# Pausing the weight loads during the state products, and spreading the sums over the down weights: a fused state-space, attention and quantised FFN kernel

## The chip, the cores and the metric

The kernel runs on all eight cores of one Trainium2 chip. Each core computes one of the eight batch entries; the cores exchange nothing. The metric is the device time in microseconds (us) of the slowest core, and lower is better.

## The reference, cut to what matters

```python
h = tok_ref(log_dt, B_ri, inv_A_real, A_imag, x, 512)   # (8, 192, 512): S4D kernel rows
h = concatenate([h, txt], axis=1)                       # (8, 320, 512)
h = h + attn_ref(layernorm(h), Wq, Wk, Wv, Wo, bo)      # 32 heads of 16, 8 key/value heads
h = h + ffn_ref(layernorm(h), w_gate, w_up, w_down)     # hidden width 2048

# tok_ref
C = B * x * (exp(dtA) - 1) / A
K = 2 * einsum('chn,hnl->chl', C, exp(dtA * l)).real    # l = 0..511

# ffn_ref: every linear layer quantises weights and activations
scale = mean(abs(w)) + 1e-5;  wq = clip(round(w / scale), -1, 1)
s = max(abs(x), -1) / 127 + 1e-5;  xq = clip(round(x / s), -128, 127)
y = einsum('bsi,oi->bso', xq, wq) * s * scale
out = qlinear(silu(qlinear(x, w_gate)) * qlinear(x, w_up), w_down)
```

A weight matrix can be rounded only when the sum of its absolute values over all of its elements is known.

## The kernel before, in words

The program is written by hand for each engine; there is no planner. Each engine runs its own list in order, and semaphores join the lists.

**Loads.** All large transfers are issued by SyncE (SP), in the order of its list. The three FFN weights are four pieces of 1 MB each. The slots `raw_slot[0..3]` take the gate pieces, and later the down pieces; `raw_slot[4..7]` take the up pieces. The list before is: parameters, constants, gate, text, `wk`, `wq`, `wv`, the four up pieces, `wo`, the bias, then (after the state tables, `s_a2` and `s_bd`) `spreads`, then the four down pieces. A down piece waits until the gate piece in its slot has been rounded (`s_gp`, `s_w1[0]`). Behind these, SP issues the small transfers of the attention (`stack`, `shifts`).

**State products.** TensorE makes the S4D kernel in eight chunks (line 428, 576 very small matmuls, each with a weight load). VectorE makes the factors of a chunk (`state_factor`, line 293, two per chunk), and GpSimd the powers in time (line 1058). For the chunks 3 to 6 (`SUMMED`) GpSimd also adds the two factors (line 1064), so that TensorE needs half of the matmuls. `s_k` counts the finished chunks. After chunk 4, TensorE adds up the gate totals over the partitions. Then follow transposes (line 438), projections (line 445), and the splits of keys and queries into three bf16 parts: `part1` on ScalarE (line 869), `rest1` on VectorE (line 1299), `part2` on ScalarE (line 873), `part3` on VectorE (line 1303).

**Attention.** 40 steps r make the rows of maxima (lines 514 and 1317); 10 steps behind them (`LAG`), 40 units n = r - 10 make the scores (lines 548 and 552) and their exponentials (line 929, two per unit on ScalarE). A pair p of key/value heads has ten units. Weighted values (lines 570 and 573) are made in the units 6 to 11, 16 to 21, 26 to 31 and behind them. Some units later, TensorE turns the outputs by token (`by_token`, line 585), VectorE normalises them (`normalise`, lines 1338 and 1340, counted by `s_no`), TensorE turns them back (`turn_outputs`, line 594), and VectorE keeps them (line 1347). At every fifth step TensorE transposes the maxima of group g (line 533) and VectorE makes the shifts (lines 1324 and 1326).

**Sums and rounding of weights.** `abs_sum` (line 810, ScalarE) sums a whole piece of gate or up; `down_abs_sum` (line 819, ScalarE) sums a quarter of a piece of down, 16 in all. Six of these lie ahead of the attention, and one in each of the units 2 to 11. `totals` (VectorE), `total` (TensorE, line 402) and `scales` (VectorE) turn the sums into a scale; for the down weights at group `SCALE_DOWN - 1` of the maxima. Then GpSimd rounds: gate at line 1069, up at line 1085, down at line 1090 (four pieces of 128x2048, float32 to int16, as soon as `s_ws` is 3). The clips to -1..1 (line 1247, int16 to bf16) all run on VectorE, behind its last shifts:

```python
pieces_left = [(m, r) for m in range(3) for r in range(PIECES)]
for p, pieces in ((2, pieces_left[:TAIL_CLIPS]), (3, pieces_left[TAIL_CLIPS:])):
    for piece in pieces:
        clip_weights(*piece)
    normalise(p)
```

So four gate clips stand ahead of `normalise(2)`, and the clips of up and down ahead of `normalise(3)`. TensorE's `turn_outputs(2)` stands at the end of unit 35, and all later units are behind it in its list.

Of the kernel before, what the change touches and what calls it, by code (L numbers as in the profile page):

```python
# [27 lines left out]
CHUNKS = HG // CH  # L28
# [34 lines left out]

PROJECT_UNITS = ((30, 0, 0), (32, 1, 0), (33, 0, 1), (34, 1, 1), (37, 0, 2))
RESIDUAL_UNIT = 42
SCALE_DOWN = 5
DOWN_ORDER = (1, 2, 0, 3)
ABS_PARTS = 4

ABS_EARLY = (4, 6)  # L70
VALUES_AT = 12
TAIL_CLIPS = 4
TOK = ((0, 128), (NH, 128), (128, 64))
# [12 lines left out]
PIECES = 4  # L86
# [36 lines left out]
def program(nc, I, out):  # L123
    ctx = ExitStack()
    with ctx:
# [21 lines left out]
        bias = sb("out_bias", [128, L])  # L147
# [182 lines left out]
        with nc.Block() as block:  # L330
            @block.sync
            def _(sp):
# [8 lines left out]
                sp.dma_start(wq, I["wq"]).then_inc(s_wqkv, 16)  # L341
                sp.dma_start(wv, I["wv"]).then_inc(s_wqkv, 16)
                for r in range(PIECES):
                    sp.dma_start(raw_slot[4 + r], I["w_up"][r]).then_inc(s_raw[4 + r], 16)
                sp.dma_start(wo, I["wo"]).then_inc(s_wo, 16)
                sp.dma_start(bias[:], I["bo"]).then_inc(s_bo, 16)
                sp.wait_ge(s_a2, 1)
                sp.wait_ge(s_bd, 2)
                sp.dma_start(spreads, I["spreads"]).then_inc(s_sel, 16)

                def load_down(r):

                    if r == 0:
                        sp.wait_ge(s_w1[0], 1)
                    else:
                        sp.wait_ge(s_gp, r)
                    sp.dma_start(raw_slot[r], I["w_down"][r]).then_inc(s_raw[r], 16)
# [13 lines left out]

                for r in DOWN_ORDER:
                    load_down(r)
                for part in range(3):
                    stack(2, part)
                shifts(0)
# [18 lines left out]
            def _(pe):  # L395
# [3 lines left out]
                def total(m0, m1, to):  # L399

                    pe.wait_ge(s_tot, m1)
                    mm(to[:, m0:m1], ones[:], tot[:, m0:m1], start=True, stop=True).then_inc(s_pt, 1)
# [51 lines left out]

                pe.wait_ge(s_h0, 2)
                project(2, TEXT)
                pe.wait_ge(s_ws, 1)
                total(1, 2, bank[6])

                pe.wait_ge(s_xb, 1)  # L460
                for c in range(FC):
# [4 lines left out]
                    ins = tr(bank[7][:, 64 * c:64 * c + 64], xb[0:64, 1, 128 * c:128 * c + 128], ident[0:64, 0:64])  # L466
                ins.then_inc(s_xp, 1)
                project(3, TEXT)
                pe.wait_ge(s_xT, 3)
                project(0, STATE).then_inc(s_pj, 1)  # L470
                project(1, STATE).then_inc(s_pj, 1)
# [292 lines left out]
            def _(act):  # L764
# [39 lines left out]
                def abs_sum(m, r, junk):  # L804

                    slot = 4 * m + r
                    act.wait_ge(s_raw[slot], 16)
                    if m == 1 and r:
                        act.wait_ge(s_abs, (1, PIECES + 1, PIECES + 2)[r - 1])
                    A(junk, raw_slot[slot], ACT.Abs, accum_out=acc[:, m, r:r + 1]).then_inc(s_abs, 1)  # L810

                def down_abs_sum(k):
# [8 lines left out]
                def down_abs_sums(k):  # L821
                    for i in range(*k):
                        down_abs_sum(i)

                def round_weights(m, r):

                    act.wait_ge(s_ws, m + 1)
                    act.wait_ge(s_abs, 2 * PIECES)
                    A(q_piece[m][r].bitcast(I16), raw_slot[4 * (m % 2) + r], ACT.Copy, scale=inv[:, m:m + 1]).then_inc(s_w1[m], 1)

                for r in range(PIECES):
# [9 lines left out]
                abs_sum(1, 2, q_piece[2][3])  # L841
                act.wait_ge(s_k, 4)
                copy_kernel(nc.scalar.copy, 0, 4).then_inc(s_kc, 1)
                abs_sum(1, 3, q_piece[0][0])
                act.wait_ge(s_k, CHUNKS - 1)
                copy_kernel(nc.scalar.copy, 4, 3).then_inc(s_kc, 1)
                round_weights(0, 0)
# [9 lines left out]

                rows_out(0, 2)
                rows_out(2, 1)
                down_abs_sums((0, ABS_EARLY[0]))  # L860

                act.wait_ge(s_xp, 2)
                nc.scalar.copy(xT[:, :, 0:128], bank[XBANK].rearrange("p (c t) -> p c t", c=FC)).then_inc(s_xT, 1)
# [17 lines left out]
                    act.wait_ge(s_on, 1)  # L881
                    nc.scalar.copy(vt[:, :, :, 0:D], bank[VBANK][:, 0:384].rearrange("p (s g d) -> p s g d", s=3, g=KVH)).then_inc(s_v, 1)

                down_abs_sums(ABS_EARLY)
                part1(0)
                part2(0)
                part1(1)
# [29 lines left out]
                for n in range(ALL + 3):  # L917
                    if n < ALL:
                        g, u = divmod(n, GU)
                        p = g // 2  # L920
                        if n == UNITS:

                            act.wait_ge(s_up, PIECES)
                        if n % UNITS == 0 and p >= 2:
                            act.wait_ge(s_av, 2 * (p - 1))
                        for h in range(2):
                            act.wait_ge(s_sc, 2 * n + h + 1)
                            dst = pr[p % 2][:, 2 * (g % 2) + u // 2, 2 * (u % 2) + h, :] if u < 4 else pr[p % 2][:, 4, 2 * (g % 2) + h, :]
                            A(dst, bank[h][:, 0:SEQ], ACT.Exp).then_inc(s_e, 1)  # L929
                    if n in (0, 1):  # L930
                        copy_spread(14 + n)
                    if n == VALUES_AT + 3 - LAG:
                        copy_values()
                    if 2 <= n < 2 + ABS_PARTS * PIECES - ABS_EARLY[1]:
                        down_abs_sum(ABS_EARLY[1] + n - 2)
                    for todo in after.get(n, ()):
                        copy_outputs(*todo)

# [192 lines left out]
            def _(dve):  # L1131
# [133 lines left out]
                scales(0, 1, bank[TOTALS])  # L1265
                dve.wait_ge(s_k, CHUNKS)
                copy_kernel(v.tensor_copy, CHUNKS - 1, 1).then_inc(s_kd, 1)
                totals(1)
                v.memset(ks[KR:KR + 2].rearrange("k h t -> k (h t)").bitcast(F32), ONES).then_inc(s_pad, 1)

                dve.wait_ge(s_h0, 1)
# [18 lines left out]
                ts(xb[:, 0, :], H0[:, 0, :], mv[:, 1, 0:1], rs[:, 1:2], ALU.subtract, ALU.mult).then_inc(s_xb, 1)  # L1290
                ts(xb[0:64, 1, :], H0[0:64, 1, :], mv[0:64, 2, 0:1], rs[0:64, 2:3], ALU.subtract, ALU.mult).then_inc(s_xb, 1)

                scales(1, 2, bank[6])

                def rest1(n):
# [294 lines left out]
```

## Time and profile before

| | |
|---|---|
| time, median of 3 runs | 191.71 us (191.47 to 192.7) |
| time of the profiled execution | 193.55 us |
| its span (slowest core, 6) | 191.7 us |
| spans of the eight cores | 188.2 to 191.7 us |
| busy: PE, DVE, ACT, POOL | 138.8, 129.1, 125.4, 58.5 us |
| chain that ended last | PE 58%, ACT 18%, issue 10%, DVE 6%, POOL 4%, DMA 2% |

PE is TensorE, DVE is VectorE, ACT is ScalarE, POOL is GpSimd. The span is counted from the first to the last instruction of a core. The chain is the sequence of work that ended last, followed back from the end; "issue" in it is time in which the engine waited for nothing that the profile shows.

### The profile page before, as it was taken

What the parts mean: (1) busy time and instruction counts of PE and PEld (TensorE: products, weight loads), DVE (VectorE), ACT (ScalarE), POOL (GpSimd) and SP (SyncE); (2) the same over time, 40 slices, a digit from 0 to 9 for tenths busy, and PEclk for the clock granted to TensorE, in tenths of its full rate; (3) what the DMA queues carried; (4) which work ended last, traced back from release to release, by engine and by line L of the source; (5) the groups of instructions that cost most, each with busy time, mean ns of one, the idle gap of its engine ahead of it and who ended that gap; (6) DMA issues with size and microseconds to landing.
All of it is one profiled execution on the core that took longest, in us unless ns stands there. A gap on an engine that the chain in (4) does not pass through costs nothing.

```text
span 191.7 us, 3671 instructions; the slowest of 8 cores (188.2 to 191.7 us)
## 1 busy us (share of the span) xinstructions
PE 138.8 (72%) x1418; PEld 80.8 (42%) x1418; DVE 129.1 (67%) x269; ACT 125.4 (65%) x251; POOL 58.5 (30%) x68
## 2 busy tenths in 40 slices
PE   0004002723869989969999899899998999899970
PEld 0003002723759967636633533434334444345540
DVE  1999999974335156964566977965674848887730
ACT  3999999992656554476899657666455147688500
POOL 2002099995561800000780097000000422211000
PEclk9999999999999999996999999999999999999997
DMA  6999999994079923034000100000000000000020
GB/s 173 238 316 304 323 368 309 332 318 140 7 238 268 313 77 86 4 86 120 1 6 2 28 3 5 0 1 5 0 0 0 0 3 0 0 0 3 0 109 27
DMA packets 6594, 20.19 MB, mean 105 GB/s; under 512 B 1010, under 2 KB 3570, under 8 KB 4658
## 3 DMA queue, kind: packets, MB, share of 16 engines
q1 hardware_dynamic: 6578, 19.97, 34.1%
q8 instruction: 11, 0.18, 0.5%
q14 instruction: 5, 0.04, 0.1%
HBM read 17.67 MB, written 0.66 MB: 96 GB/s over the span
## 4 chain that ended last, share of the span: by engine, by line
PE 58%; ACT 18%; issue 10%; DVE 6%; POOL 4%; DMA 2%; POOLq 0%; DVEq 0%; ACTq 0%
PE banks L428 6%; PE banks L600 6%; PE banks L445 6%; PE banks L514 6%; PE banks L548 5%; PE banks L570 5%; PE banks L694 3%; PE banks L715 3%; ACT work L781 3%; PE banks L492 3%; PE banks L573 2%; PE banks L552 2%; PE banks L698 2%; POOL work L1052 2%; DMA quantised_weights<-params 2%
## 5 line engine op out<-in xcount | busy, mean ns | idle before, releaser
L1317 DVE TENSOR_REDUCE maxima<-banks 128x2 f32<-128x640 f32 x40 | 32.7, 819 | 11.7 <-PE banks L514 11.3
L929 ACT ACTIVATE raw_weights<-banks 128x320 f32<-128x320 f32 x40 | 15.9, 441 | 9.3 <-PE banks L548 6.1
L929 ACT ACTIVATE work<-banks 128x320 f32<-128x320 f32 x40 | 16.8, 438 | 6.9 <-PE banks L548 4.7
L548 PE MATMUL banks<-work 98*128 98x320 bf16 x64 | 18.9, 311 | 2.2 <-ACT work L929 1.4
L428 PE MATMUL banks<-work 128*32 128x16 f32 x576 | 11.5, 215 | 10.2 <-issue 8.6
L514 PE MATMUL banks<-work 96*128 96x320 bf16 x80 | 18.1, 309 | 0.6 <-ACT work L877 0.5
L293 DVE TENSOR_TENSOR work<-work,banks 128x768 f32<-128x768 f32 x16 | 14.2, 943 | 4.1 <-PE banks L428 4.1
L428 PEld LDWEIGHTS banks<-work 128*32 128x32 f32 x576 | 11.0, 156 | 11.0 <-issue 8.9
L1085 POOL TENSOR_SCALAR quantised_weights<-raw_weights,inverse_weight_scales 128x2048 int16<-128x2048 f32 x4 | 7.8, 1973 | 24.9 <-DMA work<-quantised_weights 24.9
L810 ACT ACTIVATE quantised_weights<-raw_weights 128x2048 bf16<-128x2048 f32 x8 | 15.2, 1916 | 0.0
L694 PE MATMUL banks<-quantised_weights,raw_weights 128*128 128x512 bf16 x64 | 14.6, 379 | 0.6 <-DVE work L1435 0.5
L445 PE MATMUL banks<-quantised_weights,attention_weights 128*128 128x128 f32 (+2 forms) x72 | 14.8, 365 | 0.0
L407 PE MATMUL banks<-constants 128*128 128x128 f32 x8 | 2.0, 438 | 16.2 <-DVE moments L1181 16.2
L548 PEld LDWEIGHTS banks<-work 98*128 98x128 bf16 x64 | 6.1, 98 | 16.3 <-ACT work L929 6.2
L445 PEld LDWEIGHTS banks<-quantised_weights,attention_weights 128*128 128x128 f32 x72 | 12.6, 238 | 0.1
L600 PE MATMUL banks<-attention_weights,raw_weights 128*128 128x512 f32 x24 | 12.0, 609 | 0.0
L1095 POOL TENSOR_SCALAR row_scalars<-row_scalars 128x1 f32<-128x1 f32 x3 | 0.7, 226 | 36.8 <-DVE row_scalars L1388 36.8
L1090 POOL TENSOR_SCALAR quantised_weights<-raw_weights,inverse_weight_scales 128x2048 int16<-128x2048 f32 x4 | 7.8, 1972 | 10.6 <-DVE inverse_weight_scales L1237 10.6
L819 ACT ACTIVATE quantised_weights<-raw_weights 128x512 bf16<-128x512 f32 x16 | 10.0, 628 | 0.6 <-DMA raw_weights<-w_down 0.6
L945 ACT ACTIVATE raw_weights<-banks,row_scalars 128x512 f32<-128x512 f32 x10 | 6.8, 682 | 5.5 <-PE banks L694 4.7
L415 PE MATMUL banks<-constants,work 128*128 128x128 f32 x4 | 1.1, 431 | 12.3 <-DVE work L1251 12.3
L1435 DVE SCALAR_TENSOR_TENSOR work<-banks,row_scalars,raw_weights 128x512 f32<-128x512 f32 x10 | 7.5, 746 | 3.6 <-ACT raw_weights L945 3.3
(236 smaller groups left out, 320.2 us busy)
## 6 DMA issues: line engine op xcount, KB each, us to landing
raw_weights<-w_gate SPq DMA_DIRECT2D x4, 1024.0 KB, 13.2
raw_weights<-w_up SPq DMA_DIRECT2D x4, 1024.0 KB, 25.7
raw_weights<-w_down SPq DMA_DIRECT2D x4, 1024.0 KB, 10.4
quantised_weights<-spreads SPq DMA_DIRECT2D x1, 1152.0 KB, 15.9
attention_weights<-wq SPq DMA_DIRECT2D x1, 1024.0 KB, 19.2
attention_weights<-wo SPq DMA_DIRECT2D x1, 1024.0 KB, 31.5
work<-work SPq DMA_DIRECT2D x12, 80.0 KB, 2.9
out<-raw_weights SPq DMA_DIRECT2D x2, 256.0 KB
```

Of the source, the lines that this page charges most:

```text
L293: return tt(SF[k % RING][u].rearrange("p g (j a q) -> p (g j) a q", j=HJ, a=NP), (cosq, sinq)[u][:, c, :].unsqueeze(2).to_broadcast(shape) ...
L428: ins = mm(kernel_bank(k)[NA * j:NA * j + NA, i, :], SF[k % RING][u][:, i, NA * j:NA * j + NA], T[:, HJ * (CH * k + i) + j, :], start=(u = ...
L445: ins = mm(bank[PROJ[n]][:, tokens], w, xT[:, c, tokens], start=(c == 0), stop=(c == FC - 1))
L514: ins = mm(bank[R0 + 2 * (r % 2) + k][:, 0:SEQ], qsf[p][0:KR, 128 * t:128 * t + 128], ks[0:KR, 2 * p + t // 10, :], start=True, stop=True)
L548: ins = mm(o, ks[0:KR + 2, g, 128 * (u // 2):128 * (u // 2) + 128], qs[g // 2][0:KR + 2, GRP * (g % 2) + 2 * (u % 2) + h, :], start=True, ...
L570: ins = mm(o, vt[:, ch, g, :], pr[p % 2][:, 2 * gp + ch, j, :], start=(ch == 0), stop=False)
L600: return mm(bank[OUTB[t]], a, wo[:, pair, :], start=(pair == 0), stop=(pair == PAIRS - 1))
L694: ins = mm(bank[b[n % 2]], xqT[t % 2][:, c, :], w[:, c, 512 * n:512 * n + 512], start=(c == 0), stop=(c == FC - 1))
L810: A(junk, raw_slot[slot], ACT.Abs, accum_out=acc[:, m, r:r + 1]).then_inc(s_abs, 1)
L819: A(q_piece[2][3][:, cut], raw_slot[piece][:, cut], ACT.Abs, accum_out=acc[:, 2, k:k + 1]).then_inc(s_abs, 1)
L929: A(dst, bank[h][:, 0:SEQ], ACT.Exp).then_inc(s_e, 1)
L1317: v.reduce_max(mx[:, 2 * r:2 * r + 2], ps[:, k:k + 2, 0:SEQ], axis=AX.X).then_inc(s_mr, 1)
```

## The change

The fourth up piece waits until seven chunks of the state products are done, and everything behind it in SP's list with it. `wo` and the bias go behind the down pieces. The sum over the fourth up piece goes behind the copies of the state rows, the up totals behind the normalised rows. Of the 16 sums over the down weights, three instead of six stand ahead of the attention, and the other 13 in the units of `ABS_AT`; the scale of the down weights is made at group 7 instead of group 4 of the maxima.

```diff
-SCALE_DOWN = 5
+SCALE_DOWN = 8
-ABS_EARLY = (4, 6)
+ABS_EARLY = 3
+ABS_AT = (1, 2, 3, 4, 5, 12, 13, 14, 15, 21, 22, 24, 25)
+UP_AHEAD = 3
@@ SyncE
                 for r in range(PIECES):
+                    if r == UP_AHEAD:
+                        sp.wait_ge(s_k, CHUNKS - 1)
                     sp.dma_start(raw_slot[4 + r], I["w_up"][r]).then_inc(s_raw[4 + r], 16)
-                sp.dma_start(wo, I["wo"]).then_inc(s_wo, 16)
-                sp.dma_start(bias[:], I["bo"]).then_inc(s_bo, 16)
-                sp.wait_ge(s_a2, 1)
-                sp.wait_ge(s_bd, 2)
                 sp.dma_start(spreads, I["spreads"]).then_inc(s_sel, 16)
                 for r in DOWN_ORDER:
                     load_down(r)
+                sp.dma_start(wo, I["wo"]).then_inc(s_wo, 16)
+                sp.dma_start(bias[:], I["bo"]).then_inc(s_bo, 16)
@@ TensorE
                 project(2, TEXT)
-                pe.wait_ge(s_ws, 1)
-                total(1, 2, bank[6])
...
                 project(3, TEXT)
+                pe.wait_ge(s_ws, 1)
+                total(1, 2, bank[6])
@@ ScalarE
-                        act.wait_ge(s_abs, (1, PIECES + 1, PIECES + 2)[r - 1])
+                        act.wait_ge(s_abs, (1, PIECES + 1, PIECES + 3)[r - 1])
-                    act.wait_ge(s_abs, 2 * PIECES)
+                    act.wait_ge(s_abs, PIECES + 2)
-                abs_sum(1, 3, q_piece[0][0])
                 act.wait_ge(s_k, CHUNKS - 1)
...
                 rows_out(2, 1)
-                down_abs_sums((0, ABS_EARLY[0]))
+                abs_sum(1, 3, q_piece[2][3])
...
-                down_abs_sums(ABS_EARLY)
+                down_abs_sums((0, ABS_EARLY))
                 part1(0)
...
-                    if 2 <= n < 2 + ABS_PARTS * PIECES - ABS_EARLY[1]:
-                        down_abs_sum(ABS_EARLY[1] + n - 2)
+                    if n in ABS_AT:
+                        down_abs_sum(ABS_EARLY + ABS_AT.index(n))
@@ VectorE
-                totals(1)
                 v.memset(ks[KR:KR + 2]...)
...
+                totals(1)
                 scales(1, 2, bank[6])
```

## Rows read from the trace of the kernel before

**Rows 1.** Chain that ended last, core 6: start us, us, what

```profile
33.25 3.93 PE banks L428 x206
37.19 4.65 issue
41.83 2.48 PE banks L428 x126
44.31 3.07 issue
47.38 1.17 PE banks L428 x50
...
51.44 2.35 PE banks L428 x118
...
55.86 1.08 issue
```

**Rows 2.** Windows of core 6: window, length, busy by engine, clock, DMA, GB/s

```profile
39.00:41.00 2.00, 0.00 (x0) 0.00 (x0) 2.00 (x4) 2.00 (x3) 2.00 (x2) 1.00 0.96 301
...
49.00:51.00 2.00, 1.57 (x75) 1.46 (x74) 0.76 (x3) 1.19 (x2) 1.10 (x1) 1.00 0.03 8
```

**Rows 3.** Queue of instruction blocks, 36 to 45.5 us: packets, MB, share

```profile
q8 instruction: 2, 0.03, 1.5%
```

**Rows 4.** GpSimd's sums of state factors, core 6

```profile
38.44 5.39 POOL L1064 TENSOR_TENSOR work<-work 128x768 f32<-128x768 f32 x3 [0.41 <-DVE work L293]
45.52 1.80 POOL L1064 TENSOR_TENSOR work<-work 128x768 f32<-128x768 f32 x1 [1.70 <-DVE work L293]
```

**Rows 5.** Issue to landing of the up pieces (line 344), then down (line 357)

```profile
DMA to landing us min/median/max: 21.5/25.7/29.4
...
DMA to landing us min/median/max: 7.2/10.4/12.9
```

**Rows 6.** ScalarE ahead of the attention, core 6

```profile
64.75 0.64 ACT L819 ACTIVATE quantised_weights<-raw_weights 128x512 bf16<-128x512 f32 x1
...
66.79 0.44 ACT L869 ACTIVATE work<-banks 128x320 bf16<-128x320 f32 x1 [0.69 <-PE banks L445]
```

**Rows 7.** Windows of units 6 to 11 and 12 to 15: PE, PEld, DVE, ACT, POOL busy

```profile
96.50:104.90 8.40, 8.40 (x78) 2.91 (x75) 5.84 (x10) 8.21 (x28) 3.52 (x2) 1.00 0.01 3
104.90:109.10 4.20, 3.97 (x26) 1.98 (x24) 3.77 (x10) 3.37 (x11) 0.00 (x0) 1.00 0.15 34
```

**Rows 8.** TensorE behind unit 15: start, length, idle before and its releaser

```profile
109.65 0.35 PE L402 MATMUL banks<-abs_totals,ones 128*128 128x1 f32 x2 [0.56 <-issue]
```

**Rows 9.** GpSimd and VectorE side by side at 27 to 31 us, core 6

```profile
26.72 3.44 POOL L1052 TENSOR_TENSOR work<-work,quantised_weights 128x1536 f32<-128x1536 f32 x1
30.16 3.05 POOL L1058 TENSOR_TENSOR work<-work 128x384 f32<-128x384 f32 x3
...
28.78 1.66 DVE L1251 TENSOR_SCALAR work<-text_rows,moments,rstd 128x512 f32<-128x512 f32 x1
30.36 1.02 DVE L1252 CAST identity_bf<-constants 128x128 bf16<-128x128 f32 x1
```

**Rows 10.** VectorE's like of line 1251 at 61.8 us, GpSimd idle

```profile
61.80 0.55 DVE L1290 TENSOR_SCALAR work<-mixed_rows,moments,rstd 128x512 f32<-128x512 f32 x1 [1.16 <-POOL rstd L1042]
```

**Rows 11.** GpSimd's rounding of the down weights, core 6

```profile
110.64 7.81 POOL L1090 TENSOR_SCALAR quantised_weights<-raw_weights,inverse_weight_scales 128x2048 int16<-128x2048 f32 x4 [10.62 <-DVE inverse_weight_scales L1237]
```

**Rows 12.** VectorE's clips and what follows them, core 6

```profile
131.88 2.48 DVE L1247 TENSOR_SCALAR quantised_weights<-quantised_weights 128x2048 bf16<-128x2048 int16 x4
...
135.00 0.42 DVE L1340 TENSOR_TENSOR attention_weights<-banks,inverse_sums 128x256 f32<-128x256 f32 x1
...
137.85 4.90 DVE L1247 TENSOR_SCALAR quantised_weights<-quantised_weights 128x2048 bf16<-128x2048 int16 x8
...
145.38 0.21 DVE L1338 RECIPROCAL inverse_sums<-banks 128x8 f32<-128x8 f32 x1 [2.63 <-PE banks L585]
```

**Rows 13.** TensorE's turn of the outputs of pair 2, core 6

```profile
136.85 0.49 PE L594 MATMUL banks<-constants,attention_weights 128*128 128x128 f32 x3
```

## The prediction

> **What bounds the kernel now.** I read the chain that ended last first. Between 33 and 57 us it runs on TensorE through the state products, and it is broken by "issue", time in which TensorE waits for nothing that the profile shows [rows 1]: 4.65, 3.07 and 0.87 us in the products and 1.08 us in the transposes behind them. The matmul counts say what this is. The breaks come after 206 matmuls, then after 126 and 124 (two of the 402 line are among the next 128), so every 128 matmuls. With their weight loads these are 256 instructions, and no semaphore wait stands at the first break, in the middle of chunk 2. The queue of instruction blocks moves 0.03 MB in 2 packets in that time [rows 3], so one block is 16 KB and one such break ends with one block. TensorE is starved of instructions. Each block needs 2.5 us to execute and its successor comes later than that.
>
> Second, the windows: while the first block was missing the DMA engines were 0.96 busy at 301 GB/s; at 49 to 51 us they were idle [rows 2]. From the start of one block to the start of the next it took 5.55 us in the loaded stretch (41.83 to 47.38) and 4.06 us in the quiet one (47.38 to 51.44) [rows 1]. For the first break: the block before it began 78 matmuls after 33.25, at 33.25 + 78/206 x 3.93 = 34.74 us, and the next came at 41.83, so 7.1 us.
>
> Third, the attention. In the units 6 to 11 TensorE is busy 8.40 of 8.40 us and ScalarE 8.21; in the units 12 to 15 it is 3.97 and 3.37 of 4.20 [rows 7]. TensorE is the bound, with ScalarE close behind it only where the sums are.
>
> **The change part by part.**
>
> *Pause of the loads.* The up pieces land 3.3 us apart ((29.4 - 21.5 + 1.9 between their issues) / 3), the first at 7.2 + 21.5 = 28.7, the third so at 35.2 us [rows 5] (the four issues stand at 7.2 to 9.1 us). Then nothing is left in the queue until chunk 7 of 8. Three blocks come at quiet pace: 34.74 + 4.06 = 38.8, 42.9, 47.0 in place of 51.44: 4.4 us earlier [rows 1]; I take 4.3, as the first still meets half a microsecond of load. Bounds: if the first block is not helped at all, 41.83 + 2 x 4.06 = 49.95, 1.5 us. If blocks came at once, data would bound: GpSimd ends its first three sums at 43.83 and needs 1.80 for the fourth [rows 4], so chunk 6 starts at 45.6 and the products end near 48.5 in place of 53.8, 5.3 us. The block behind them is asked for at the same offset from the resumed loads as before (its transfers flow some 2 us after chunk 7 of 8 there, and the first down piece was issued at the same distance), so its 1.08 us stay. The moved sums and totals of up are free: the sum takes an idle stretch of ScalarE, the total on TensorE (0.3 us) only changes places.
>
> The Trainium skill, "Runtime: NRT & Kernel Launch", section "Instruction fetch mechanics", says that the code comes in blocks of 16 KiB (256 instructions), fetched ahead by the sequencer, and that crossing a block is mostly hidden, as issue is slower than the fetch. The block size agrees with my count; that it is hidden does not, with 8.6 us of breaks in the products. By that rule the pause would have nothing to give (rival C).
>
> *First down piece later.* Before, it was alone and took 7.2 us to land [rows 5]. Now the fourth up piece (3.3 us) and `spreads` (1.15 MB, 3.7 us) are ahead of it: 14.2 us behind the resume at 47.0 + 0.4 = 47.4, so 61.6. Three sums of 0.62 us each stand ahead of `part1(0)` on ScalarE [rows 6] and end at 63.5, where part1 would be due at 66.79 - 4.3 = 62.5. Everything on the chain waits for part1: +1.0 us. Bounds 0 (piece lands at 60.6) and 2.5 (transfers a quarter slower). `wo` and the bias land near 75 us; the bias is needed only by GpSimd's additions ahead of the up rounding at 92 us, `wo` at unit 30: 0. The `stack` transfers behind them in SP's list are needed at step 10: 0.
>
> *Sums moved between units.* Leaving the units 6 to 11 gives nothing, TensorE is full there. In the units 12 to 15 four sums of 0.62 us meet 4.20 - 3.37 = 0.83 us of room: +1.6 us of ScalarE work beyond it. But TensorE waits 0.56 us at 109.1 for outputs that VectorE keeps [rows 8], and the two exponentials ahead of it can come late by as much; followed through the two score banks I get +0.5 there, +0.2 for the units 21 to 25, +0.1 for unit 1, and -0.3 for the scale that leaves this place: +0.5. Bounds -0.3 and +3.0 (all work beyond the room counted in both places).
>
> *The scale of down comes 15 steps later, and GpSimd's rounding with it.* This part I hold for the decisive one. Before, the four roundings ran at 110.64 to 118.45 [rows 11], beside VectorE's reductions. Now the scale is ready at step 41, near 131.8 us in times of the old profile, and VectorE starts its 12 clips there [rows 12]. Is there a row in which VectorE does such work beside GpSimd? Line 1251, 128x512 within SBUF, takes 1.66 us; its like at line 1290 takes 0.55 with GpSimd idle [rows 9, 10]. It ends at 30.44, just behind the end of GpSimd's line 1052 at 30.16. The small cast after it, begun at 30.36, takes 1.02 us and ends at 31.38, just behind the first of GpSimd's 1.02 us products that began at 30.16. So VectorE's fast form waited for GpSimd's whole instruction, and GpSimd's next one came in between two of VectorE's. Cores 0, 2 and 4 show the same (1.65 to 1.69 and 1.02 us). The int16 clip does 2048 elements in 0.62 us, over three a nanosecond; no row shows it beside GpSimd.
>
> For that clip the Trainium skill, "SBUF — State Buffer", section "Who interferes with whom", says that VectorE's `tensor_scalar` in its two-port modes and any GpSimd instruction exclude each other for the whole instruction, the first to issue winning.
>
> Taking turns: the rounding starts at 131.9, ahead of the first clip at 132.4; four roundings of 1.95 and four clips of 0.62 take 10.3 us, so the gate clips end at 142.2 in place of 134.36. `normalise(2)` takes to 135.42 before [rows 12], now 143.3. TensorE stood at `turn_outputs(2)` at 136.85 [rows 13]; it now stands until 143.3 with all later units behind it: +6.4 us. The eight other clips then run alone and end 2.6 us ahead of `normalise(3)`, as before [rows 12]: 0. Bounds: 0 if they don't exclude each other. If VectorE keeps its turn through its four clips, these end at 136.3 and TensorE is late by 0.6; the three roundings left (5.9 us) then fall among the eight clips, which had 2.6 us of room and keep 0.6 of shift: +2.7 more, 3.3 in all.
>
> *Sum.* -4.3 + 1.0 + 0.5 + 6.4 = +3.6 us. The profiled execution is 193.55 us with a span of 191.7, 1.8 above the median; the terms are lengths of its slowest core and I set them against the median of 191.71: 195.3 us.
>
> **The rivals.**
>
> *A, faster: GpSimd and the clips don't hinder each other.* For it: the longest stretch of rounding beside VectorE in this trace cost nothing, though beside reductions from PSUM. Against: rows 9. Then -4.3 + 1.0 + 0.5 = -2.8: 188.9 us. It decides once the gate clips end less than 1.4 us late.
>
> *B: VectorE keeps its turn.* -4.3 + 1.0 + 0.5 + 3.3 = +0.5: 192.2 us. Against: the cast that stood behind line 1251 lost its turn.
>
> *C: the pause gives nothing.* The block period would be the same under load; the three measured ones (7.1, 5.55, 4.06) speak against it. 195.3 + 4.3 = 199.6 us, or 193.2 with A.
>
> **How the numbers follow.** Forecast 0.50, A 0.27, B 0.12, C 0.11 (of it 0.03 at 193.2). A measurement of this kernel tells about 1% (1.9 us) from no change: below 189.8 is faster, above 193.6 slower. The forecast's own range, with its bounds for the landing, the sums and the pause, is 193.5 to 197.5; 0.48 of it is slower. A is faster in 0.24. B is the same in 0.11, C slower in 0.09. Together faster 0.25, same 0.17, slower 0.58. The range reaches from 188.0, which takes in most of A, to 197.5; left out are C's upper case and the low end of A.
>
> **What would show it.** The issue breaks in line 428 shrink from 8.6 to about 4.3 us, blocks begin 4.1 us apart, and the products end near 49.5. Line 819 waits for a transfer ahead of part1. Units 12 to 16 take 0.5 us more. Line 1090 begins 0.5 us ahead of the first clip; the four gate clips take 10 us with about 2.6 us from end to end, and TensorE waits some 6 us for line 1340 at line 594. The prediction is wrong if the gate clips take 2.5 us beside the rounding, if the breaks stay, or if ScalarE's sums delay the chain by more than 3 us.

## The result, and the profile after

| | before | changed |
|---|---|---|
| time, median of 4 runs | 192.03 us (191.47 to 192.7) | 198.01 us (197.57 to 198.67) |
| ratio to before | | 1.0312 (95%: 1.0264 to 1.036) |
| profiled execution: spans of the cores | 188.2 to 191.7 us | 194.3 to 196.2 us |

The change makes the kernel slower by 6.0 us. The forecast was 195.3 us, with a range of 188.0 to 197.5. In some executions the cores of one die show a lower granted clock and take longer; of the profiles used here only that of e1 is of such an execution, and its stages behind part1 are not compared.

To find the place I take the first start of certain lines on each of the eight cores, and their mean (TensorE, but for part1). The slowest core alone misleads here: in the profile before, core 6 was 2.1 us behind the mean of the cores where the normalised rows are turned. The changed kernel's line numbers are 2 or 3 higher.

| mean start, us | before | changed | later by |
|---|---|---|---|
| transposes behind the state products (L438) | 53.73 | 48.96 | -4.8 |
| turn of the normalised rows (L462) | 61.20 | 55.86 | -5.3 |
| `part1(0)` on ScalarE (L869) | 64.76 | 63.70 | -1.1 |
| first spreading, of the keys (L492) | 67.13 | 65.80 | -1.3 |
| first score (L548) | 81.71 | 83.07 | +1.4 |
| first weighted value (L570) | 94.42 | 96.43 | +2.0 |
| `turn_outputs(2)` (L594) | 134.50 | 139.15 | +4.7 |
| first product of the residual (L605) | 141.65 | 147.26 | +5.6 |

From the last place on the distance no longer changes (last `down` product: 5.6). So the kernel is ahead until the normalised rows are turned, and what follows takes it away: 4.2 us are lost ahead of part1, 2.7 between the spreading and the first score, 0.6 from there to the first weighted value, 2.6 between that and `turn_outputs(2)`, and 1.0 behind that.

*The pause.* The changed kernel's chain on core 6 (start us, us, what), to be read against [rows 1]:

```profile
38.27 1.70 POOL work L1066
...
43.63 1.81 POOL work L1066
...
45.58 1.07 PE banks L431 x48
...
48.37 14.56 DMA raw_weights<-w_down
...
63.50 1.41 ACT quantised_weights L822 x5
```

The long breaks are gone: GpSimd's sums of factors now set the products, as in the forecast's bound of "near 48.5" (they end at 48.33). On TensorE one issue wait of 0.55 us is left among them. A little later the chain is a single transfer, the first down piece, for 14.56 us.

*The piece, and what its lateness does.* ScalarE and TensorE, core 6 of the changed kernel (start us, us, instruction, idle before and its releaser), then the landing of the four down pieces, to be read against [rows 5]:

```profile
62.96 0.63 ACT L822 ACTIVATE quantised_weights<-raw_weights 128x512 bf16<-128x512 f32 x1 [5.73 <-DMA raw_weights<-w_down]
...
64.81 0.41 ACT L871 ACTIVATE work<-banks 128x320 bf16<-128x320 f32 x1
```
```profile
66.92 2.62 PE L495 MATMUL banks<-work,quantised_weights 128*96 128x320 bf16 x9 [4.98 <-DVE work L1305]
```
```profile
DMA to landing us min/median/max: 14.6/17.6/20.8
```

The piece landed 14.6 us behind its issue (forecast: 14.2), at 62.9 (61.6). ScalarE stood idle for 5.73 us until then, and TensorE for 4.98 us behind its last projection. The windows of that stretch (window, length, busy PE, PEld, DVE, ACT, POOL, granted clock, DMA share, GB/s), the first two of them as in [rows 2]:

```profile
39.00:41.00 2.00, 1.01 (x55) 0.94 (x51) 2.00 (x4) 2.00 (x3) 2.00 (x2) 1.00 0.00 0
49.00:51.00 2.00, 2.00 (x14) 2.00 (x13) 1.12 (x1) 0.73 (x3) 2.00 (x2) 1.00 0.96 307
...
63.00:65.00 2.00, 0.00 (x0) 0.00 (x0) 0.00 (x0) 2.00 (x7) 0.00 (x0) 1.00 0.99 336
65.00:67.00 2.00, 0.08 (x1) 0.12 (x2) 1.21 (x3) 1.02 (x3) 0.00 (x0) 0.83 1.04 340
67.00:69.00 2.00, 2.00 (x8) 1.37 (x9) 0.91 (x3) 1.18 (x3) 0.00 (x0) 0.50 0.99 352
69.00:71.00 2.00, 1.49 (x6) 0.71 (x5) 0.84 (x3) 0.78 (x2) 0.00 (x0) 0.50 0.91 356
71.00:73.00 2.00, 2.00 (x10) 1.32 (x9) 1.09 (x3) 0.84 (x2) 0.00 (x0) 0.50 0.97 383
```

The loads are off at 39 to 41 and on at 49 to 51, the other way round than before. Behind the idle time TensorE's granted clock falls to 0.50, which is 1.2 GHz, for the very matmuls that everything has waited for: the nine of the first three spreadings take 2.62 us, where six of them take 0.98 us at full clock (in the experiment e7, below).

*The rounding beside the clips*, core 6; GpSimd [rows 11], VectorE [rows 12], TensorE [rows 13]:

```profile
132.74 9.71 POOL L1092 TENSOR_SCALAR quantised_weights<-raw_weights,inverse_weight_scales 128x2048 int16<-128x2048 f32 x4 [33.27 <-DVE inverse_weight_scales L1239]
```
```profile
133.06 5.69 DVE L1249 TENSOR_SCALAR quantised_weights<-quantised_weights 128x2048 bf16<-128x2048 int16 x4
...
140.82 6.39 DVE L1249 TENSOR_SCALAR quantised_weights<-quantised_weights 128x2048 bf16<-128x2048 int16 x8
```
```profile
L1249 DVE TENSOR_SCALAR quantised_weights<-quantised_weights x12: 675/680/2377, 133.1 to 146.5; 128x2048 bf16<-128x2048 int16 x12
```
```profile
139.25 0.33 PE L597 MATMUL banks<-constants,attention_weights 128*128 128x128 f32 x1 [1.31 <-DVE attention_weights L1342]
139.87 0.44 PE L597 MATMUL banks<-constants,attention_weights 128*128 128x128 f32 x2 [0.29 <-DVE attention_weights L1342]
```

They do hinder each other: the four roundings take 9.71 us instead of 7.81, the four gate clips 5.69 instead of 2.48. The longest clip takes 2377 ns, most take 680. Instruction by instruction, GpSimd's first rounding holds the first clip (133.06 to 135.25); the second clip follows it at once, then GpSimd's second rounding, which the trace shows from 134.69, ends at 137.61 and holds the third clip, and the fourth follows at once. So VectorE gets two clips for each of GpSimd's turns, not one, and the gate clips end at 138.75 after 5.69 us instead of about 10. TensorE waits 1.6 us for `normalise(2)`, not 6; on core 6 the clock falls to 0.50 once more at 142 to 144 us. So of the 2.6 us lost between the first weighted value and `turn_outputs(2)` only a part is this wait. From the first score of unit 6 to that of unit 35 the mean of the cores is 42.45 us, before 41.29: 1.2 us are lost in the units, ahead of the wait.

### The profile page after: what moved, and what is told of

It is laid out like the page before. It is cut to its first block, busy times and chain, and to the rows that moved or that the text cites. A ratio compares the mean times of both kernels' runs of the same rounds, so it can differ in the third digit from the quotient of the medians.

```text
span 196.2 us, 3670 instructions; the slowest of 8 cores (194.3 to 196.2 us)
## 1 busy us (share of the span) xinstructions
PE 141.8 (72%) x1418; PEld 81.1 (41%) x1418; DVE 134.2 (68%) x269; ACT 125.4 (64%) x251; POOL 60.6 (31%) x68
## 4 chain that ended last, share of the span: by engine, by line
PE 43%; DVE 25%; DMA 9%; ACT 9%; issue 6%; POOL 4%; SPq 1%; DVEq 0%; ACTq 0%; POOLq 0%
DMA raw_weights<-w_down 7%; PE banks L573 6%; PE banks L517 5%; PE banks L603 4%; PE banks L551 4%; DVE work L295 4%; PE banks L495 3%; POOL work L1066 3%; DVE quantised_weights L1249 3%; PE banks L697 3%; PE banks L718 3%; ACT quantised_weights L822 3%; PE banks L576 2%; PE banks L701 2%; PE banks L555 2%
## 5 line engine op out<-in xcount | busy, mean ns | idle before, releaser
L1092 POOL TENSOR_SCALAR quantised_weights<-raw_weights,inverse_weight_scales 128x2048 int16<-128x2048 f32 x4 | 9.7, 2444 | 33.3 <-DVE inverse_weight_scales L1239 33.3
L517 PE MATMUL banks<-work 96*128 96x320 bf16 x80 | 18.7, 317 | 0.5 <-ACT work L879 0.5
L697 PE MATMUL banks<-quantised_weights,raw_weights 128*128 128x512 bf16 x64 | 14.6, 379 | 0.6 <-DVE work L1437 0.5
L495 PE MATMUL banks<-work,quantised_weights 128*96 128x320 bf16 x48 | 11.4, 370 | 5.0 <-DVE work L1305 5.0
L448 PE MATMUL banks<-quantised_weights,attention_weights 128*128 128x128 f32 (+2 forms) x72 | 13.2, 330 | 0.0
L603 PE MATMUL banks<-attention_weights,raw_weights 128*128 128x512 f32 x24 | 12.6, 634 | 0.0
L1249 DVE TENSOR_SCALAR quantised_weights<-quantised_weights 128x2048 bf16<-128x2048 int16 x12 | 12.1, 1072 | 0.0
L1087 POOL TENSOR_SCALAR quantised_weights<-raw_weights,inverse_weight_scales 128x2048 int16<-128x2048 f32 x4 | 7.8, 1973 | 11.2 <-DMA work<-quantised_weights 11.2
L448 PEld LDWEIGHTS banks<-quantised_weights,attention_weights 128*128 128x128 f32 x72 | 10.9, 204 | 0.2
L495 PEld LDWEIGHTS banks<-work,quantised_weights 128*96 128x96 bf16 x48 | 7.0, 155 | 8.1 <-issue 6.1
```

Source lines behind the costliest of these rows:

```text
L448: ins = mm(bank[PROJ[n]][:, tokens], w, xT[:, c, tokens], start=(c == 0), stop=(c == FC - 1))
L495: ins = mm(spread_bank(i), matrices[:, h, part, :], qp[n][:, part, :], start=(part == 0), stop=(part == 2))
L517: ins = mm(bank[R0 + 2 * (r % 2) + k][:, 0:SEQ], qsf[p][0:KR, 128 * t:128 * t + 128], ks[0:KR, 2 * p + t // 10, :], start=True, stop=True)
L603: return mm(bank[OUTB[t]], a, wo[:, pair, :], start=(pair == 0), stop=(pair == PAIRS - 1))
L697: ins = mm(bank[b[n % 2]], xqT[t % 2][:, c, :], w[:, c, 512 * n:512 * n + 512], start=(c == 0), stop=(c == FC - 1))
L1249: ts(q_piece[m][r], q_piece[m][r].bitcast(I16), -1.0, 1.0, ALU.max, ALU.min).then_inc(s_w2, 1)
```

## The experiments

Each diff is against the changed kernel, except for e3 and e10, which start from the kernel before. Times are medians; the ratio is to the kernel before, run on the same chip.

**Is it the first piece, and how much of it is clock?** Without sums ahead of the attention nothing there waits for the piece:

```diff
-ABS_EARLY = 3
+ABS_EARLY = 0
-ABS_AT = (1, 2, 3, 4, 5, 12, 13, 14, 15, 21, 22, 24, 25)
+ABS_AT = (1, 2, 3, 4, 5, 12, 13, 14, 15, 21, 22, 23, 24, 25, 26, 27)
```

> The changed kernel, but no sum over the down weights stands ahead of the attention: all 16 lie in the units 1 to 5, 12 to 15 and 21 to 27, so that ScalarE doesn't wait for the first down piece ahead of part1. Theory (the late first down piece stalls ScalarE, all engines behind it, and costs TensorE its clock): line 871 first runs near 59.5 us in place of 64.8, no TensorE wait of 5 us, no half clock at 67 to 73 us; the first score near 77 us in place of 83.4; time 198.0 - 6.0 = 192.0 us, less 0.5 or more 0.5 for the three sums that are added late. Rival 1 (the projected keys wait for the spreads, which land near 60 us, or for another late load): part1 early but the first score not before 82; time 196 to 198 us. Rival 2 (only the 5 us count, not the clock): 193.5 us.

Measured 193.29 us, ratio 1.0064 (1.002 to 1.0109): 4.7 us less than the changed kernel. part1 begins at 59.58 (mean of the cores) instead of 63.70, so the piece costs 4.1 us there. e6 and e9 below, where nothing waits for the piece or it comes first, begin part1 at 59.39 and 59.54. Something new is late, on core 6 by 3.15 us:

```profile
79.48 0.43 PE L551 MATMUL banks<-work 98*128 98x320 bf16 x1 [3.15 <-DMA work<-attention_weights]
```

This is the transfer of the first shifts, which stands in SP's list behind the loads that now flow until then. In e6 below, with the bias ahead of the pause, the same wait is 0.36 us on core 6.

The next two kernels leave the wait and give TensorE matmuls to do in it, whose results nobody uses:

```diff
                 project(2, STATE).then_inc(s_pj, 1)
+                keep_clock(bank[3], 38)      # e7: 17
```

> The changed kernel with 38 matmuls of 128 columns added behind the projections, into a bank that is not read any more, where TensorE would wait some 5 us for the parts of the keys. They change no result. Theory (half of the loss between 66 and 83 us is TensorE's clock): granted clock stays at full at 66 to 75 us; line 495 x9 and what follows run at 0.14 us a matmul; the first score 1.5 to 2.5 us earlier; time 196.0 us. Rival (the clock costs nothing there, as TensorE waits for the copies of ScalarE anyway): 198.0 us.

Measured 200.19 us, ratio 1.0428 (1.0359 to 1.0496). The number of them was wrong: each such matmul is two instructions, and the 76 hold the spreading up, which starts at 70.34 instead of 65.80. The clock stays at 1.00:

```profile
63.02 8.65 PE L410 MATMUL banks<-constants 128*128 128x128 f32 x76
```

From the spreading to the first score it takes 14.46 us instead of 17.27. The kernel is slower, and this stretch of it is 2.8 us shorter. With 17 of them, which fit into the wait:

> The changed kernel with 17 matmuls (34 instructions, 3.9 us) behind the projections into a bank that is free, instead of 38, which took 8.65 us and held up the keys by 4.5 us. Theory: TensorE's wait for the keys falls below 1 us and its clock stays full at 66 to 75 us; from the first spread to the first score 14.5 us instead of 17.3, as with 38; time 198.0 - 2.5 = 195.5 us. Rival (part of the 2.8 us is VectorE's wait beside GpSimd's bias additions, not the clock): 16 us there, 197 us.

Measured 195.35 us, ratio 1.0178 (1.0112 to 1.0244), as expected. The spreading and the two windows on core 6 that had clock 0.50:

```profile
65.43 0.98 PE L496 MATMUL banks<-work,quantised_weights 128*96 128x320 bf16 x6
```
```profile
67.00:69.00 2.00, 1.45 (x10) 0.85 (x8) 1.15 (x3) 1.19 (x4) 0.00 (x0) 1.00 1.02 328
69.00:71.00 2.00, 1.93 (x14) 1.71 (x15) 1.35 (x4) 0.84 (x3) 0.00 (x0) 1.00 0.95 348
```

The spreading begins as late as ever (65.64), and the stretch behind it, up to the first score, takes 14.43 us. (part1 is 1.0 us earlier in this execution, at 62.72, and the added matmuls use that up.) So the lower clock alone costs 2.7 us by the medians, on top of the waiting. The third way is the order of the loads:

```diff
-                sp.dma_start(spreads, I["spreads"]).then_inc(s_sel, 16)
...
+                load_down(DOWN_ORDER[0])
+                sp.dma_start(spreads, I["spreads"]).then_inc(s_sel, 16)
-                for r in DOWN_ORDER:
+                for r in DOWN_ORDER[1:]:
                     load_down(r)
```

> The changed kernel with the first down piece issued ahead of the spreads, everything else kept. Theory: the late piece costs twice, once in the wait of ScalarE ahead of part1 and once in the clock that falls to half behind TensorE's idle time. The spreads took about 3.7 us of the loads ahead of the piece, so part1 begins near 60.2 instead of 63.7 (mean of the cores), TensorE idles under 2.5 us at the spreading, the granted clock stays at 1.00 up to 75 us, and from the spreading to the first score it takes 14.5 us instead of 17.3: 198.0 - 3.5 - 2.7 = 191.8 us. Rival: the transfers share the engines, so that the piece gains less than 2 us by going first and the spreads become late instead; then part1 begins near 62, the idle time stays over 4 us, and the time is 196 to 197 us.

Measured 192.45 us, ratio 1.0036 (0.9995 to 1.0077): one transfer moved past another takes off 5.6 of the 6.0 us. part1 begins at 59.54. ScalarE of core 6, then TensorE of core 0 and two of its windows:

```profile
58.37 0.63 ACT L823 ACTIVATE quantised_weights<-raw_weights 128x512 bf16<-128x512 f32 x1 [0.63 <-DMA raw_weights<-w_down]
```
```profile
78.36 0.30 PE L552 MATMUL banks<-work 98*128 98x320 bf16 x1 [1.86 <-DMA work<-attention_weights]
79.62 0.45 PE L518 MATMUL banks<-work 96*128 96x320 bf16 x2 [0.96 <-DMA work<-work]
```
```profile
77.00:79.00 2.00, 0.30 (x1) 0.10 (x1) 0.65 (x2) 1.97 (x5) 2.00 (x3) 1.00 0.36 82
...
83.00:85.00 2.00, 2.00 (x10) 1.64 (x9) 0.82 (x1) 1.78 (x6) 0.00 (x0) 0.50 0.37 89
```

The first stretch is as forecast, but the shifts and the split queries now wait behind the loads, and on this core the clock falls behind that wait instead. From the spreading to the first score it takes 15.9 us, not 14.5. The time came out 0.6 us above the expectation.

**The scale of down and the rounding.** Early scale, and the sums early enough for it:

```diff
-SCALE_DOWN = 8
+SCALE_DOWN = 5
...
-ABS_AT = (1, 2, 3, 4, 5, 12, 13, 14, 15, 21, 22, 24, 25)
+ABS_AT = tuple(range(1, 14))
```

> The changed kernel, but the scale of the down weights is made at group 4 of the maxima as before, and the 13 late sums lie in the units 1 to 13; the loads pause. Theory (GpSimd's rounding and VectorE's clips exclude each other, and TensorE waits): roundings of 1.95 us each near 111 to 119 us, gate clips 2.5 us, no wait at line 597, no half clock at 141 to 145 us; of the 4.5 us between the first score and the end that the changed kernel loses against before, 3.7 come back: 198.0 - 3.7 = 194.3 us. Rival (the place of the sums costs, not the rounding): the sums in every unit cost as much or more, 197.5 to 199 us.

Measured 194.61 us, ratio 1.0144 (1.0067 to 1.0221). Rounding and clips lie apart on core 6 and have their old lengths:

```profile
111.03 7.81 POOL L1092 TENSOR_SCALAR quantised_weights<-raw_weights,inverse_weight_scales 128x2048 int16<-128x2048 f32 x4 [11.03 <-DVE inverse_weight_scales L1239]
```
```profile
132.28 2.48 DVE L1249 TENSOR_SCALAR quantised_weights<-quantised_weights 128x2048 bf16<-128x2048 int16 x4
```

This moved two things, the scale and the places of the sums. To part them, the same sums with the late scale:

```diff
-ABS_AT = (1, 2, 3, 4, 5, 12, 13, 14, 15, 21, 22, 24, 25)
+ABS_AT = tuple(range(1, 14))
```

> The changed kernel with its 13 sums in the units 1 to 13, but the scale of down at group 7 as in the changed kernel; it differs from the kernel with the early scale by the place of the scale alone. Theory (the late rounding beside the clips costs, the place of the sums hardly): gate clips 5.7 us, half clock behind the turn of pair 2; from the first weighted value to the residual 50.0 to 50.8 us, against 47.8 with the early scale and 50.8 in the changed kernel; time 197.3 us. Rival (the sums in the units 12 to 25 cost most of it): 48.5 us there and 195.3 us.

Measured 197.06 us, ratio 1.0264 (1.0206 to 1.0322). Against e2 the late scale costs 2.4 us (197.06 - 194.61). The two intervals overlap a little, but no run of one kernel comes within 2 us of the other, and the stretch from the first weighted value to the residual says the same: 50.05 us here, 47.84 in e2. Against the changed kernel the places of the sums cost 0.9 us (198.01 - 197.06), which overlapping intervals don't tell from nothing; the units say more. From unit 6 to unit 35 it takes 41.86 us here, 42.45 in the changed kernel (and the same 42.45 in e3 below): 0.6 us. The clips take 5.69 us here too. Next, the clips taken out of the rounding's way, all 12 behind `normalise(2)`:

```diff
-TAIL_CLIPS = 4
+TAIL_CLIPS = 0
```

> The changed kernel, but no gate clip stands ahead of the normalising of pair 2: all 12 stand ahead of that of pair 3. Theory (GpSimd's roundings stretch the four gate clips from 2.5 to 5.7 us, and TensorE waits for what stands behind them): TensorE finds pair 2 ready, no wait at line 597 and no half clock at 141 to 145 us; from the first weighted value to the turn of pair 2 it takes 41.0 us instead of 42.7. The 12 clips start near 137.5 and end near 146 us, and pair 3 is due near 146.5: the end comes 2.5 to 3.5 us earlier, 195.0 us. Rival (the 12 clips in one piece are late for pair 3 by as much as was won): 197.5 to 198.5 us.

Measured 197.33 us, ratio 1.0284 (1.0215 to 1.0353), nearer to the rival. VectorE and TensorE of core 6:

```profile
136.64 8.93 DVE L1249 TENSOR_SCALAR quantised_weights<-quantised_weights 128x2048 bf16<-128x2048 int16 x12
```
```profile
146.07 0.33 PE L597 MATMUL banks<-constants,attention_weights 128*128 128x128 f32 x1 [1.50 <-DVE attention_weights L1342]
```

TensorE no longer waits at `turn_outputs(2)` (from there to the residual 7.15 us as before, instead of 8.1), but 12 clips are more than the room ahead of `normalise(3)` holds, and it waits there instead: from the residual to the first gate product the mean is 12.3 us instead of 10.3. The wait was moved, not removed.

**The sums and the scale without the pause.** The kernel before with its loads, but `ABS_EARLY = 3`, the changed `ABS_AT` and `SCALE_DOWN = 8`:

```diff
-SCALE_DOWN = 5
+SCALE_DOWN = 8
...
-ABS_EARLY = (4, 6)
+ABS_EARLY = 3
+ABS_AT = (1, 2, 3, 4, 5, 12, 13, 14, 15, 21, 22, 24, 25)
...
```

> The kernel before with its loads as they were; only the sums are moved (three early, 13 in the units of the changed kernel) and the scale of down is made at group 7. Theory: the sums cost 1.0 us and the roundings beside the clips 3.5 to 4 us: 192.0 + 4.7 = 196.7 us. Rival (the whole loss comes from the loads, the second half costs nothing once TensorE has its clock): 192 to 193 us.

Measured 194.67 us, ratio 1.0171 (1.0084 to 1.0258), 2 us less than expected. Behind the first weighted value it loses what was expected (from there to the residual 51.6 us, before 47.2). But it starts the attention earlier: part1 at 63.08, before 64.76, with the same products and loads ahead of the transposes. Of that, 1.0 us is there at the transposes already, where the two kernels are alike. So the profiled execution of the kernel before was a late one in its first part; it took 193.55 us, 1.5 above the median. By the ratio this kernel costs 3.3 us; the moved sums (1.2 us, from the units) and the late scale (2.4, e8 against e2) add up to 3.6.

**The pause without the rest.** All 16 sums in the units 1 to 16, the scale at group 6, and the bias ahead of the pause:

```diff
-SCALE_DOWN = 8
+SCALE_DOWN = 6
...
-ABS_EARLY = 3
-ABS_AT = (1, 2, 3, 4, 5, 12, 13, 14, 15, 21, 22, 24, 25)
+ABS_EARLY = 0
+ABS_AT = tuple(range(1, 17))
...
                     if r == UP_AHEAD:
+                        sp.dma_start(bias[:], I["bo"]).then_inc(s_bo, 16)
                         sp.wait_ge(s_k, CHUNKS - 1)
...
                 sp.dma_start(wo, I["wo"]).then_inc(s_wo, 16)
-                sp.dma_start(bias[:], I["bo"]).then_inc(s_bo, 16)
```

> The pause of the loads kept, with the bias ahead of it; no sum ahead of the attention; all 16 in the units 1 to 16, the scale of down at group 5, so that GpSimd rounds near 115 to 125 us, ahead of the clips. Theory (pause gains 5 us, the late first piece took them, the late rounding took 3.6 us): projected keys as early as without early sums (first spread near 62 us), from the first weighted value to the turn of pair 2 40.7 us and from there to the residual 7.2 us as before: 193.3 - 3.5 = 189.8 us, and 189 if the early bias spares VectorE's waits at 76 to 80 us. Rival (the sums in every unit cost what the earlier start gives): 192 to 193 us.

Measured 188.66 us, ratio 0.9816 (0.9753 to 0.988): faster than both kernels. The same sums over the down weights and the same scale, but built on the kernel before, without a pause:

```diff
-SCALE_DOWN = 5
+SCALE_DOWN = 6
...
-ABS_EARLY = (4, 6)
+ABS_EARLY = 0
+ABS_AT = tuple(range(1, 17))
...
```

> The version with no sum over the down weights ahead of the attention and the scale of down at group 6, which took 188.66 us with the pause, here with the loads of the kernel before: no pause, wo and the bias in their old place. What it takes more is the worth of the pause on its own. Theory: 5.3 us, by the mean start of the turn of the normalised rows over the cores (61.20 before, 55.9 with the pause), so 194.0 us. The size that was forecast, 4.3 us, would give 193.0 us. Rival: the pause is worth little once the sums are out of the way, as another wait stands between the products and the scores: under 191 us.

Measured 192.36 us, ratio 0.9988 (0.9947 to 1.0029). So the pause is worth 3.7 us by the medians, 3.3 by the ratios (1.7% of 192). That holds for the pause with what comes with it: between these two kernels the places of `wo`, of the bias, and of the last up sum and the up totals differ as well. e10's chain on core 6 shows the breaks in the unpaused products:

```profile
37.45 4.22 issue
...
44.15 2.24 issue
...
49.59 0.87 issue
```

They sum to 7.3 us, in the profile before to 8.6 [rows 1]. The transposes come 3.6 us later than with the pause (52.36, 48.77), the turn of the normalised rows too (59.32, 55.70), and so does the last `down` product (180.78, 177.19). So all of it arrives at the end. The 5.3 us of the table above hold 1.9 by which the profiled execution before was later than this one (61.20, 59.32).

**The bias.** It was forecast to cost nothing where it landed. Its GpSimd additions in the changed kernel, core 6, and the VectorE step beside them:

```profile
76.45 1.26 POOL L1079 TENSOR_TENSOR mixed_rows<-mixed_rows,out_bias 128x512 f32<-128x512 f32 x1 [19.58 <-DMA out_bias<-bo]
```
```profile
77.12 0.95 DVE L1305 TENSOR_TENSOR work<-work 128x320 bf16<-128x320 f32 x1
```

Such a step takes 0.48 us otherwise. The bias issued just ahead of the pause:

```diff
...
                     if r == UP_AHEAD:
+                        sp.dma_start(bias[:], I["bo"]).then_inc(s_bo, 16)
                         sp.wait_ge(s_k, CHUNKS - 1)
...
-                sp.dma_start(bias[:], I["bo"]).then_inc(s_bo, 16)
```

> The changed kernel with the transfer of the bias issued just ahead of the pause instead of behind the down pieces. Forecast: nothing waits for the bias before GpSimd's roundings of up, so 198.0 us. Theory: GpSimd's additions of the bias fall at 76 to 80 us beside VectorE's steps of the maxima, and from the first score to the first weighted value it took 13.4 us instead of 12.7; without that the time is 197.4 us, the additions lie ahead of 63 us, and no step of VectorE's part3 takes 0.95 us.

Measured 197.1 us, ratio 1.0274 (1.0215 to 1.0334): 0.9 us less than the changed kernel, but with overlapping intervals, so it isn't settled that the bias costs anything, though its GpSimd additions now lie at 56 us and the VectorE step on core 6 is back at 0.48 us. The run shows something else. The spans of two of its cores, then ScalarE and a window of core 5, and the same of core 6:

```profile
core 5: 196.0 us, clock 0.963
core 6: 188.6 us, clock 0.990
```
```profile
62.64 0.63 ACT L822 ACTIVATE quantised_weights<-raw_weights 128x512 bf16<-128x512 f32 x1 [4.59 <-DMA raw_weights<-w_down]
```
```profile
67.00:69.00 2.00, 2.00 (x9) 1.11 (x7) 1.05 (x3) 1.06 (x3) 0.00 (x0) 0.50 0.87 319
```
```profile
58.43 0.63 ACT L822 ACTIVATE quantised_weights<-raw_weights 128x512 bf16<-128x512 f32 x1 [1.35 <-DMA raw_weights<-w_down]
```
```profile
67.00:69.00 2.00, 2.00 (x15) 1.84 (x14) 1.49 (x2) 0.42 (x1) 0.00 (x0) 1.00 1.01 336
```

On core 6 the down piece landed at 58.4, part1 began at 60.29 and the clock stayed at 1.00 up to 85 us; on core 5 part1 began at 64.49. At the first score core 5 is 7.4 us behind (84.46, 77.07), and the spans are 7.4 us apart as well. One program, one execution: 4.2 us of lateness of one transfer, and another 3.2 us behind it in the stretch with the lower clock.

## Why the prediction was wrong in size, and its direction partly luck

The kinds of cost and the gain were forecast: the pause gives, the late piece and the rounding beside the clips take. Their sizes were not.

| term | forecast | measured | by |
|---|---|---|---|
| pause | -4.3 (-1.5 to -5.3) | -3.7 | e6 against e10 |
| first down piece later | +1.0 (0 to 2.5) | +6.1, what the other rows leave of the 6.0 | taken away by e9 5.6, by e1 4.7; as single stretches 3.5 of wait (4.2 in the profiled execution) and 2.7 of clock (e7) |
| sums moved between units | +0.5 (-0.3 to 3.0) | +1.2 | units 6 to 35, changed and before |
| rounding beside the clips | +6.4 (0 or 3.3) | +2.4 | e8 against e2 |

The term that the prediction held for the decisive one was 4.0 us too large, the late piece 5.1 us too small. That the sum is only 2.7 us off is luck: the two errors nearly cancel. So is much of the direction. With the forecast's own +1.0 for the piece and the measured sizes of the other three, the sum would be +0.9 us (-3.7 + 1.0 + 1.2 + 2.4), which is no change that these runs could tell. The kernel is slower because of the term that the prediction put at 1 us.

**First down piece later: the step that failed.** The landing was forecast within 1.3 us. What was wrong is the time at which part1 would be due: 66.79 - 4.3 = 62.5. Without a wait it begins at 59.4 to 59.6 (e1, e6, e9). The figure of 66.79 is that of the slowest core of one execution. 2.0 us of it is its distance to the mean of the cores (64.76). Most of this lies in the break in its transposes, which only three of the eight cores have, and in slow projections behind (24 matmul instructions in 5.29 us, with the pause 3.50); the prediction said that the break would stay, and it went. Another 2.0 us is that execution's own lateness, as e10 with the same loads has a mean of 62.79. From there 3.6 us of pause lead to 59.2. So the lateness is not 63.5 - 62.5 = 1.0 but 63.7 - 59.5 = 4.2, by means of the cores; the bound of 2.5 us doubted the transfer and never the due time. The 4.2 is itself of one execution. In six other profiles the three early sums also wait for a piece that is loaded behind the `spreads` (e2, e4, e5, e7, e8, e11); there part1 begins at 62.7 to 63.2. Over all seven the lateness is 3.5 us. By the prediction's own last sentence, a delay of more than 3 us here was a sign of its being wrong.

**The clock behind the wait: a term that the sum didn't have.** A wait of 5 us on TensorE costs 2.7 us more behind its end, since the granted clock goes to 0.50 (e7). The Trainium skill, "TensorE: Matmul & The Clock Gate", section "What's actually happening", says that the throttled state is the default and that activity releases it; the trace agrees, with 0.83 and then 0.50 behind the 4.98 us of idle time on core 6, and 1.00 throughout where e7 filled them.

**Rounding beside the clips: right in kind, too large.** They hold each other up, as [rows 9] let expect and rival A denied. But the forecast let them take strict turns. VectorE's second clip starts directly behind its first and GpSimd gets in after that, so the gate clips are 3.2 us late instead of 7.9, of which TensorE's own room takes about half. With the eight others (6.39 instead of 4.90 us) and the lower clock behind the wait it makes 2.4 us; what each of these gives was not taken apart. The price lies below rival B's 3.3, whose picture, VectorE keeping its turn through all four clips, isn't what happened either. By the section "Who interferes with whom" of the Trainium skill's "SBUF — State Buffer", which the prediction names, the first to issue wins. The trace agrees for the first pair: the clip of 2.2 us stands behind a rounding that began 0.3 us earlier. For the next pair the starts that the trace shows don't decide: the second rounding is shown from 134.69, the second clip from 135.18, and the clip went first and took 0.68 us.

**Pause.** The mechanism held: with the DMA engines idle the breaks of 8.6 us shrank to 0.55, and the products ended at 48.33, at the bound by GpSimd's sums rather than at 49.5. Rival C fell with e6 against e10. The worth of 3.7 us is still under the 4.3 of the forecast, although more of the breaks went than it assumed. The reason is the same late execution: without a pause the breaks on core 6 come to 7.3 us in e10 and not to 8.6, and the mean of the cores to 6.9 and not to 8.1.

**Sums between units.** The units 12 to 15 take 1.0 us more than before (5.41, 4.37), and from unit 21 to unit 26 it takes 1.1 more (6.85, 5.78), where 0.5 and 0.2 were forecast; between and behind them about half of that comes back. TensorE waits 0.61 us for ScalarE on core 6 at 106.4 us, where before it had no such wait.

Not settled: the 0.9 us of the bias, which the intervals don't tell from nothing, and why the clock's fall hits some cores behind a wait of 2 us at the first score in e9 and not others.

## What to carry to other kernels

Before costing a wait for a transfer that is made later, take the time at which it will be needed from the mean of the cores and of more than one execution, and subtract everything that the change removes ahead of it; a bound on the landing alone is half a bound. A wait of several microseconds on TensorE may have to be priced with the half clock behind it, here 2.7 us behind 5 us. A pause of the loads is worth having when code blocks starve TensorE, but what is behind it in the queue must be ordered by need: with no sum ahead of the attention that needs the resumed loads, the scale of the down weights made early and the bias ahead of the pause (e6), the kernel is 1.8% faster than before instead of 3.1% slower.

## What the runs showed of the hardware

- Blocks of instructions that came 5.6 to 7.1 us apart beside loads of 300 GB/s were hardly waited for with the loads paused (0.55 us in 576 matmul instructions).
- An instruction of VectorE that GpSimd holds up is followed by one that isn't: clips of 2.2 to 2.4 and of 0.68 us alternate beside roundings that stretch from 1.95 to 2.9 us.
- The same down piece landed at 58.4 us on one core and at 62.6 on another in one execution (e11), although the products, which release the loads, ended within 1 us of each other on all cores.
- A float32 matmul of 128x128 counts as two instructions on TensorE in these traces (38 written, 76 shown in e4). The 576 shown for the state products are 288 written ones.
